# Five instead of four row tiles gathered by their nonzeros, with the row lists laid out on the chip and the order of the late work rewritten

## The chip, the cores and the metric

One of the eight cores of a Trainium2 chip runs the program. Its engines are TensorE (PE; PEld is its weight load), VectorE (DVE), ScalarE (ACT), GpSimd (POOL) and SyncE (SP, which here only issues transfers); each works through its own instructions in order and waits on semaphores. The metric is the device time of one execution in microseconds (us). A profiled execution has a span (first to last instruction) and its own time, a little longer.

## The reference, cut to what matters

`x` is 2048 x 512 and `adj` is 2048 x 2048, with a nonzero diagonal and about two more nonzeros in each row.

```python
h = maximum(layernorm(x), 0)
# 4-bit quantisation: integers, with the scales multiplied back behind the products
support = relu(act_quant(h) @ weight_quant(weight))        # 2048 x 512
x = x + adj @ act_quant(support)                           # the large product
h = maximum(layernorm(x), 0)
x = x + gnn(h, adj, pairs, wq, bq, wk, bk)                 # attention, masked by 1 - adj
```

`mask = (1 - adj).astype(bool)` leaves an entry unmasked only where `adj` is exactly 1. With none such the attention of a row falls on its diagonal alone, so that the second layer adds `h` itself. The kernel counts entries at or above one and runs a general branch if there are any; with the given data it never does.

## The kernel before, in words

Rows of `x`, `support` and `adj` come in 16 tiles of 128 (`T` = 16). The product `adj @ support_q` needs fp32 accuracy, so every chunk of `adj` is split into `hi` (fp16, written by ScalarE, `split_piece` and `split_hi`) and `lo` (`raw - hi` in fp32r, a subtraction on VectorE or GpSimd: `lo_of_piece`, `split_lo`). TensorE multiplies `hi` by the fp16 copy `sup_h` and `lo` by the fp32r copy `sup`.

**First phase.** A software pipeline over the column tiles j. ScalarE rounds the normalised tile (`round_h`, into `h_i`). It has to be turned by 128 x 128 blocks: tiles 0 to 5 (`TURN` = 6) by TensorE (`transposes`, into PSUM), tiles 6 to 15 by a transposing DMA on SP's queue into `h_iT`. VectorE bounds it (`bound_hT`, L1055), TensorE projects it (`support`, L1361), ScalarE rectifies (`relu_sup`), VectorE writes `sup_h` and `sup` (`quantise_sup`, L1059 and L1060). Meanwhile `aggregate_first(j)` (L1374, L1379) adds column tile j to the row tiles 0 to 3, whose chunks of `adj` arrive in 16 pieces of 512 columns. A step of the loop on TensorE is support(j-1), aggregate_first(j-2) and, while tiles are turned there, transposes(j).

**Second phase.** Row tiles 4 to 15 in order. A dense one (`aggregate`) takes 16 matmuls with `hi` and 16 with `lo` (L1435, L1441). The row tiles in `SPARSE`, here 9, 11, 13 and 15, are gathered (`aggregate_picked`): for each, 3 x 128 candidate columns that hold a nonzero, and the tile's own diagonal block. Only 14 matmuls remain (L1409 to L1418).

**The lists of the gathered tiles.** Half-tiles of `adj` are loaded (`load_half`, on ScalarE's queue), VectorE reduces each column over the tile (`flag_half`, L1072), `list_values` gives a nonzero column its number, TensorE turns the values (`list_members`, after the `hi` matmuls of tile 4), and VectorE takes the 48 largest of each of 8 lists per tile by six rounds of max and match-replace (`find`). `find_places` adds the offsets, and `turn_lists` on SP writes the places to DRAM (`at_d`) and reads them back into `at_sb` with another layout. GpSimd then issues three gathers of rows of `adj` (`gather_rows`, L824) and three of rows of `sup_d` (`gather_sup`, L836) per tile, with `second_root` between them. ScalarE makes `high` (fp16, `split_high`; two buffers, so that number n waits until TensorE is done with gathered tile n-2: `wait_used`) and `wide` (`widen`), VectorE makes `rest` (`split_rest`, L1110).

**What follows a row tile.** On VectorE: `residual(t)` adds the product to `x` and takes mean and variance (L1260, L1015, L1020, L1025); GpSimd takes the inverse root (`second_root`, L743); ScalarE rectifies (`relu2`); VectorE writes `result(t)` (L1122); SP stores it. `count_row` sums up the flags for the general branch. The last row tile goes in two column halves (`last_residual`, `last_result`), the second of which uses another PSUM bank and waits for residual 13.

The order on every engine is written out by hand: SP's loads and stores, ScalarE's late list, GpSimd's gathers and roots, VectorE's late list of residual, split and result.

Of the kernel before, what the change touches and what calls it, by code (L numbers as in the profile page):

```python
# [36 lines left out]
SPARSE = (9, 11, 13, 15)  # L37
# [4 lines left out]
def gnn_kernel(nc, x, adj, adj_t, adj_u, adj_g, weight, pairs, wq_t, bq, wk_t, bk, is_pair, sup_d, at_d, out):  # L42
# [13 lines left out]
    TURN = 6  # L56
    AHEAD, FURTHER = 8, 12
# [10 lines left out]
    HALF = CHUNK // 2  # L68
    dense_late = [t for t in range(GT, T) if t not in SPARSE]
    ND = GT + len(dense_late)  # L70
    WIDE = 2
    POOL_LO = [0] + list(range(10, 4 * (GT + 1)))
# [3 lines left out]
    with ctx:  # L76
# [48 lines left out]
        base = sb("base", [P, 1 + 2 * S], F32)  # L125
# [19 lines left out]
        h_iT = over("h_iT", [P, SLOTS, KD, P], I16, w_at + 4 * (D + 8))  # L145
# [3 lines left out]
        narrow = over("narrow", [P, S, BLOCKS * D], F16, w_q_at)  # L149
        rest = over("rest", [P, S, (BLOCKS + 1) * P], F32R, raw_at + (RAW + 1) * CHUNK * 4)  # L150
# [3 lines left out]
        found_at = over("found_at", [P, 2, PICKED], I32, w_at + 4 * SPAN + 4 * PICKED)  # L154
# [29 lines left out]
        second_ln = [(0, GT)] + [(t, 1) for t in range(GT, T)]  # L184
        second_roots = [(0, GT), (4, 4), (8, 2), (10, 2)] + [(t, 1) for t in range(12, T)]
# [10 lines left out]
        base_ready = sem("base_ready")  # L196
# [3 lines left out]
        members_in = sem("members_in")  # L200
        found_ready = sem("found_ready")
        beyond_ready = sem("beyond_ready")
        at_out = sem("at_out")
        at_in = sem("at_in")
# [34 lines left out]
        h_turned = [sem(f"h_turned{b}") for b in range(SLOTS)]  # L239
# [89 lines left out]
        def wait_lo(eng, k):  # L329
            if k <= GT:  # L330
                for p in range(4 * k, 4 * k + 4):
                    wait_lo_piece(eng, p)
            else:
                eng.wait_ge(lo_ready, k - GT)

        def base_at(i):

            return base[:, 1 + S + i:2 + S + i]
# [22 lines left out]
        def picked(n):  # L361

            return raw[:, RAW, n * (BLOCKS + 1) * P:(n + 1) * (BLOCKS + 1) * P]
# [37 lines left out]
        def _(sp):  # L401
# [15 lines left out]
            def load_own(n):  # L417

                t = SPARSE[n]
                sp.wait_ge(flagged, 2 * S)  # L420
                sp.dma_start(picked(n)[:, BLOCKS * P:], adj_t[t, :, t * P:(t + 1) * P]).then_inc(own_in[n], 16)
# [6 lines left out]

            def turn_lists():

                sp.wait_ge(found_ready, 2)
                sp.dma_start(at_d.rearrange("y (q s) -> q y s", s=PICKED), found_at[0:S * LISTS, :, :]).then_inc(at_out, 16)
                sp.wait_ge(at_out, 16)
                for y in range(2):
                    sp.dma_start(at_sb[:, y, :].rearrange("p (n j) -> p n j", j=BLOCKS),
                                 at_d[y].rearrange("(n p j) -> p n j", n=S, j=BLOCKS)).then_inc(at_in, 16)
# [20 lines left out]
            for j in range(TURN, T):  # L457
                wait_h(sp, j)
                if j >= TURN + SLOTS:

                    wait_hT(sp, j - SLOTS)
                sp.dma_start_transpose(h_iT[:, j % SLOTS, :, :], h_i[:, j % SLOTS, :]).then_inc(h_turned[j % SLOTS], 16)
                if j == 11:

                    load_adj(GT)
# [6 lines left out]
            for n in range(S):  # L472
                load_own(n)
            load_adj(GT + 3)
            load_adj(GT + 4)
            turn_lists()
            for k in range(GT + 5, ND):
                load_adj(k)
            for t in range(T - 1):
                store(t)  # L480
# [37 lines left out]
        def _(act):  # L518
# [33 lines left out]
            def round_h(j):  # L552

                act.wait_ge(nb_ready, first_no(j) - EARLY)
                if SLOTS <= j < SLOTS + TURN:
# [69 lines left out]
            for j in range(4, T + 2):  # L625
# [4 lines left out]
                elif 11 <= j < 15:  # L630
                    load_half(act, j - 7)
# [950 lines left out]
```

## Time and the profile before

| | us |
|---|---|
| median of three runs (lowest, highest) | 142.11 (135.99, 142.57) |
| profiled execution: its own time | 137.11 |
| profiled execution: its span | 135.3 |
| busy: PE / DVE / ACT / POOL | 115.7 / 113.2 / 95.9 / 70.7 |
| busy shares of the span | 86% / 84% / 71% / 52% |
| granted TensorE clock, mean | 0.981 |

The profile's page gives busy time by engine, the span in slices, the chain of work that ended last and the costliest groups of instructions. The timeline lists the instructions of an engine in order of time; records of neighbouring instructions overlap a little, so that the distance between two starts is what an instruction costs in a row of them. "Idle before" names what released a waiting instruction.

### The profile page before, as it was taken

The page shows a single profiled execution, that of the slowest core. Times are in us where ns is not written, and L with a number is a line of the kernel's source. Part 1 is how long each engine was busy: PE and PEld are TensorE (multiplying, and loading weights), DVE is VectorE, ACT ScalarE, POOL GpSimd, SP SyncE. Part 2 cuts the span into 40 slices and gives each one's busy share as a digit, 9 for nine tenths or more (in the row PEclk, how much of TensorE's full clock was granted, in tenths as well). Part 3 has the DMA queues.
Part 4 walks back from the last instruction along what each step waited for, and adds up shares of the span by engine and source line. Part 5 has one row for each costly group of instructions (what it writes and reads, how often), then busy time and mean ns, then how long its engine had stood idle before and what let it go on. Part 6 is the DMA issues. An engine that isn't in the chain of part 4 may idle for free.

```text
span 135.3 us, 1932 instructions
## 1 busy us (share of the span) xinstructions
PE 115.7 (86%) x558; PEld 69.5 (51%) x558; DVE 113.2 (84%) x249; ACT 95.9 (71%) x145; POOL 70.7 (52%) x104
## 2 busy tenths in 40 slices
PE   0198999979989699999999999999999999999200
PEld 0195445535543255554757565666747647568200
DVE  0789999858978996994999999999819999999990
ACT  3578787776749979748999997919909949936200
POOL 2464634234841844992000079897987897890120
PEclk9999999999999999999999999999999999999975
DMA  4999999999699999999895499616525433426422
GB/s 113 363 410 402 402 421 385 325 208 214 132 312 296 222 227 302 339 384 406 264 366 202 42 380 425 222 39 224 183 82 163 123 104 136 136 78 233 157 73 97
DMA packets 18288, 32.45 MB, mean 240 GB/s; under 512 B 7841, under 2 KB 10658, under 8 KB 16738
## 3 DMA queue, kind: packets, MB, share of 16 engines
q1 hardware_dynamic: 15730, 24.29, 53.8%
q10 hardware_dynamic: 1584, 5.64, 14.0%
q0 software_dynamic: 960, 2.36, 6.2%
q8 instruction: 6, 0.10, 0.3%
q14 instruction: 8, 0.07, 0.2%
HBM read 24.66 MB, written 6.30 MB: 229 GB/s over the span
## 4 chain that ended last, share of the span: by engine, by line
POOL 25%; DVE 24%; issue 20%; PE 12%; ACT 9%; DMA 7%; DVEq 0%; ACTq 0%; POOLq 0%
POOL narrow L836 8%; POOL lo L755 5%; DVE st L1015 5%; PE acc L1361 5%; POOL raw L824 4%; DVE ring L1122 4%; DVE x_sb L1260 3%; POOL rs L743 3%; ACT junk L540 3%; DMA h_iT<-h_i 3%; DMA w_sb<-weight 3%; ACT z_sup L567 2%; PE acc L1379 2%; PE acc L1374 2%; ACT hi L525 2%
## 5 line engine op out<-in xcount | busy, mean ns | idle before, releaser
L1441 PE MATMUL acc<-sup,lo 128*128 128x512 f32 x128 | 32.0, 402 | 0.0
L1435 PE MATMUL acc<-sup_h,hi 128*128 128x512 f16 x128 | 29.0, 380 | 0.0
L1441 PEld LDWEIGHTS acc<-sup,lo 128*128 128x128 f32 x128 | 24.0, 188 | 5.7
L540 ACT ACTIVATE junk<-raw,below 128x2048 uint8<-128x2048 f32 x12 | 23.9, 1994 | 0.4
L824 POOL DMA_INDIRECT raw<-adj_g,at_sb x12 | 11.9, 993 | 19.1 <-DMA at_sb<-at_d 16.1
L1379 PE MATMUL acc<-sup,lo 128*128 128x512 f32 x64 | 21.5, 447 | 0.3 <-DVE sup L1060 0.3
L836 POOL DMA_INDIRECT narrow<-sup_d,at_sb x12 | 19.4, 1619 | 3.7 <-issue 3.7
L1435 PEld LDWEIGHTS acc<-sup_h,hi 128*128 128x128 f16 x128 | 11.9, 98 | 15.4 <-issue 2.1
L1015 DVE BATCH_NORM_STATS2 st<-x_sb 128x6 f32<-128x512 f32 x29 | 19.4, 686 | 0.4
L1361 PE MATMUL acc<-w_q,h_qT 128*128 128x512 bf16 x64 | 16.4, 381 | 2.8 <-DVE h_qT L1055 2.7
L1374 PE MATMUL acc<-sup_h,hi 128*128 128x512 f16 x64 | 17.1, 380 | 0.6 <-DVE sup_h L1059 0.6
L1115 DVE TENSOR_TENSOR lo<-raw,hi 128x2048 fp32r<-128x2048 f32 x7 | 16.0, 2281 | 1.8 <-ACT hi L532 1.8
L755 POOL TENSOR_TENSOR lo<-raw,hi 128x512 fp32r<-128x512 f32 x11 | 13.2, 1213 | 5.9 <-ACT hi L525 5.9
L532 ACT ACTIVATE hi<-raw 128x2048 f16<-128x2048 f32 x7 | 13.3, 1902 | 3.6 <-PE acc L1379 2.4
L743 POOL TENSOR_TENSOR rs<-ve,minus_half 128x2 f32<-128x2 f32 (+2 forms) x16 | 12.5, 782 | 6.4 <-DVE ve L1025 6.1
L567 ACT ACTIVATE z_sup<-acc,cn 128x512 int16<-128x512 f32 x16 | 10.9, 682 | 6.6 <-PE acc L1361 6.6
L1379 PEld LDWEIGHTS acc<-sup,lo 128*128 128x128 f32 x64 | 11.8, 189 | 4.8 <-DVE sup L1060 0.9
L559 ACT ACTIVATE h_i<-x_sb,nb,rs 128x512 int16<-128x512 f32 x14 | 11.1, 806 | 3.5 <-POOL nb L786 3.5
L1122 DVE SCALAR_TENSOR_TENSOR ring<-ring,rs,x_sb 128x512 f32<-128x512 f32 x15 | 10.7, 752 | 3.5 <-POOL rs L743 3.5
L583 ACT ACTIVATE wide<-narrow 128x1536 fp32r<-128x1536 f16 x4 | 6.0, 1488 | 10.5 <-DMA narrow<-sup_d,at_sb 10.5
L589 ACT ACTIVATE ring<-x_sb,mv 128x512 f32<-128x512 f32 x15 | 10.0, 710 | 3.6 <-DVE ve L1025 2.6
L525 ACT ACTIVATE hi<-raw 128x512 f16<-128x512 f32 x20 | 12.3, 617 | 0.0
(117 smaller groups left out, 152.9 us busy)
## 6 DMA issues: line engine op xcount, KB each, us to landing
raw<-adj_t SPq DMA_DIRECT2D x11, 1024.0 KB, 8.2
raw<-adj_t ACTq DMA_DIRECT2D x8, 512.0 KB, 5.5
out<-ring SPq DMA_DIRECT2D x15, 256.0 KB, 2.6
x_sb<-x SPq DMA_DIRECT2D x3, 1024.0 KB, 14.3
sup_d<-sup_h SPq DMA_DIRECT2D x4, 512.0 KB
w_sb<-weight SPq DMA_DIRECT2D x4, 258.0 KB, 4.0
raw<-adj_t ACTq DMA_DIRECT2D x1, 1024.0 KB, 5.2
x_sb<-x SPq DMA_DIRECT2D x1, 512.0 KB, 6.1
```

The costliest lines, as they stand in the source:

```text
L540: nc.scalar.activation(junk[:, :], raw[:, k % RAW, :], ACT.Relu, bias=below[:, :], accum_out=screen[:, k:k + 1]).then_inc(screened, 1)
L743: nc.gpsimd.tensor_tensor(rs[:, a:a + m], ve[:, a:a + m], minus_half[:, 0:m], ALU.pow).then_inc(r_ready, 1)
L755: nc.gpsimd.tensor_tensor(lo[:, k % PARTS, cols], raw[:, k % RAW, cols], hi[:, k % PARTS, cols], ALU.subtract).then_inc(lo_by_pool, 1)
L824: nc.gpsimd.indirect_dma_start(picked(n)[:, j * P:(j + 1) * P], None, adj_g, bass.IndirectOffsetOnAxis(ap=at_sb[:, 0, n * BLOCKS + j:n * B ...
L836: nc.gpsimd.indirect_dma_start(narrow[:, n, j * D:(j + 1) * D], None, sup_d, bass.IndirectOffsetOnAxis(ap=at_sb[:, 1, n * BLOCKS + j:n * B ...
L1015: return nc.vector.bn_stats(st[:, t, :], x_sb[:, t, :])
L1122: nc.vector.scalar_tensor_tensor(ring[:, t % RING, :], ring[:, t % RING, :], rs[:, t:t + 1], x_sb[:, t, :], ALU.mult, ALU.subtract).then_i ...
L1361: ins = nc.tensor.matmul(ps_S[j % 2][:, :], h_qT[:, j % 2, k * P:(k + 1) * P], w_q[:, k, :], start=(k == 0), stop=(k == KD - 1))
L1374: nc.tensor.matmul(acc[t][:, :], part(hi, k % PARTS, at), sup_h[:, j, :], start=(j == 0), stop=False)
L1379: ins = nc.tensor.matmul(acc[t][:, :], part(lo, k % PARTS, at), sup[:, j, :], start=False, stop=(j == T - 1))
L1435: nc.tensor.matmul(bank[:, cols], part(hi, k % PARTS, j), sup_h[:, j, cols], start=(j == 0), stop=False)
L1441: ins = nc.tensor.matmul(bank[:, cols], part(lo, k % PARTS, j), sup[:, j, cols], start=False, stop=(j == T - 1))
```

## The change

Row tile 14 joins the gathered ones, so that tiles 13, 14 and 15 are all gathered. There are five tiles' lists, ten half loads and ten flag steps. Gathered rows and places have four buffers (`TAKEN`), and the fifth tile waits for the first to be used; `high` still has two. All tiles are turned on TensorE, and the transposing DMAs go. The way of the lists through DRAM goes too: TensorE copies each list to the partitions that need it (`spread_lists`, five small matmuls inside tile 5) and VectorE picks and offsets the places (`list_offsets`, `place_lists`). Every `raw - hi` subtraction on VectorE becomes a scalar_tensor_tensor. The first `hi` and `lo` pieces run a step ahead, GpSimd takes pieces 8 and 9 and the whole `lo` of tile 5 as well, and starts most of its pieces only when VectorE has written a given `sup`. The second roots come in fewer groups, and the late orders on SP, ScalarE, GpSimd and VectorE are rewritten. Hunks that only rename, allocate or index are left out below.

```diff
-SPARSE = (9, 11, 13, 15)
+SPARSE = (9, 11, 13, 14, 15)
...
-    WIDE = 2
-    POOL_LO = [0] + list(range(10, 4 * (GT + 1)))
+    WIDE, TAKEN = 2, 4
+    POOL_LO = [0] + list(range(8, 4 * (GT + 1)))
+    PACED = {10: (8,), 12: (9, 10)} if POOL_LO[1] == 8 else {12: (10,)}
+    PACED_TO = 11
...
-        second_ln = [(0, GT)] + [(t, 1) for t in range(GT, T)]
-        second_roots = [(0, GT), (4, 4), (8, 2), (10, 2)] + [(t, 1) for t in range(12, T)]
+        second_ln = [(0, 2), (2, 2)] + [(t, 1) for t in range(GT, T)]
+        second_roots = [(0, GT), (4, 4), (8, 4)] + [(t, 1) for t in range(12, T)]
...
@@ SP @@
-            for j in range(TURN, T):
-                wait_h(sp, j)
...
-                sp.dma_start_transpose(h_iT[:, j % SLOTS, :, :], h_i[:, j % SLOTS, :]).then_inc(h_turned[j % SLOTS], 16)
...
-            for n in range(S):
+            for n in range(TAKEN):
                 load_own(n)
...
-            turn_lists()
...
             for t in range(T - 1):
+                if t == 6:
+                    load_own(4)
                 store(t)
...
@@ ScalarE, first phase, step j @@
-                if j < T - 2:
+                if j < 7:
                     split_piece(j)
-                elif j <= T:
-
-                    split_piece(2 * j - T + 2)
+                elif j == 7:
+                    split_piece(7)
+                    split_piece(8)
+                elif j < T - 2:
+                    split_piece(j + 1)
...
@@ ScalarE, end of the late order @@
             split_high(2)
             widen(2)
             screen_ones(10)
+            relu2(8)
+            relu2(9)
             relu2(10)
-            relu2(11)
-            screen_ones(11)
             split_high(3)
             widen(3)
+            split_high(4)
+            relu2(11)
+            widen(4)
             relu2(12)
...
@@ GpSimd @@
-            for p in POOL_LO[1:]:
-                lo_of_piece(p)
+                for p in PACED.get(a, ()):
+                    pool.wait_ge(sup_ready, p)
+                    lo_of_piece(p)
...
+            for p in range(PACED_TO, 4 * (GT + 1)):
+                pool.wait_ge(sup_ready, min(p, T))
+                lo_of_piece(p)
+            for q in range(4):
+                wait_hi(pool, GT + 1)
+                cols = slice(q * PIECE, (q + 1) * PIECE)
+                nc.gpsimd.tensor_tensor(lo[:, (GT + 1) % PARTS, cols], raw[:, (GT + 1) % RAW, cols],
+                                        hi[:, (GT + 1) % PARTS, cols], ALU.subtract).then_inc(lo_five, 1)
...
             gather_rows(1)
             gather_sup(1)
-            second_root(1)
             gather_rows(2)
             gather_sup(2)
-            second_root(2)
+            second_root(1)
             gather_rows(3)
             gather_sup(3)
+            gather_rows(4)
+            second_root(2)
+            gather_sup(4)
...
@@ VectorE @@
             def bound_hT(j):
-                if j < TURN:
-                    dve.wait_ge(hqT_in_psum, j + 1)
-                    turned = psT_i[j % 2]
-                else:
-                    dve.wait_ge(h_turned[j % SLOTS], 16 * ((j - TURN) // SLOTS + 1))
+                dve.wait_ge(hqT_in_psum, j + 1)
...
+            def place_lists():
+                dve.wait_ge(offsets_ready, 2)
+                dve.wait_ge(lists_spread, 1)
+                chain(nc.vector.tensor_tensor(of_turn[:, :, :],
+                                              acc[7][:, 0:S * PICKED].rearrange("p (k u) -> p k u", u=DEEP),
+                                              turn[:, :].unsqueeze(1).to_broadcast([P, S * BLOCKS, DEEP]), ALU.mult))
+                chain(nc.vector.tensor_reduce(placed[:, :], of_turn[:, :, :], AX_X, ALU.add))
+                nc.vector.tensor_tensor(at_sb[:, 0, :].rearrange("p (n j) -> p n j", j=BLOCKS),
+                                        placed.rearrange("p (n j) -> p n j", j=BLOCKS),
+                                        list_base[:, 2:2 + S].unsqueeze(2).to_broadcast([P, S, BLOCKS]),
+                                        ALU.add).then_inc(at_ready, 1)
+                nc.vector.tensor_scalar(at_sb[:, 1, :], placed[:, :], list_base[:, 1:2], None, ALU.add).then_inc(at_ready, 1)
...
-                nc.vector.tensor_tensor(rest[:, n, :], picked(n), high[:, n % 2, :],
-                                        ALU.subtract).then_inc(rest_ready, 1)
+                nc.vector.scalar_tensor_tensor(rest[:, n % TAKEN, :], picked(n), 1.0, high[:, n % 2, :],
+                                               ALU.mult, ALU.subtract).then_inc(rest_ready, 1)
...
             quantise_sup(7)
             lo_of_piece(7)
+            flag_half(0)
             normalise(first_no(13), stats(13))
             bound_hT(9)
             quantise_sup(8)
-            lo_of_piece(8)
-            flag_half(0)
+            flag_half(1)
+            list_offsets()
             stats(14)
             bound_hT(10)
             quantise_sup(9)
-            lo_of_piece(9)
             normalise(first_no(15), stats(15))
-            flag_half(1)
+            flag_half(2)
...
@@ VectorE, end of the late order @@
             residual(10)
+            split_rest(2)
             residual(11)
+            split_rest(3)
+            split_rest(4)
+            count_row()
             result(8)
...
             result(9)
             result(10)
             result(11)
+            residual(12)
+            residual(13)
+            residual(14)
+            last_residual(T - 1)
             result(12)
             result(13)
...
             result(14)
             dve.wait_ge(last_var, 1)
             last_result(T - 1)
...
@@ TensorE @@
+            def spread_lists():
+                pe.wait_ge(found_ready, 1)
...
+                for n in range(S):
+                    ins = nc.tensor.matmul(acc[7][:, n * PICKED:(n + 1) * PICKED], spread[rows, n, :], found_16[rows, :],
+                                           start=True, stop=True)
...
-                    if t == GT:
-                        list_members()
-                    wait_lo(pe, k)
+                        if t == GT and j == 4:
+                            list_members()
+                        if t == GT + 1 and j == 8:
+                            spread_lists()
...
-                if j < TURN:
+                if j < T:
                     aggregate_first(j - 2, range(GT // 2))
                     transposes(j)
```

## Rows read from the trace of the kernel before

**Rows 1.** Timeline of TensorE: start us, length us, engine, line, operation, tiles, [idle before].

```profile
22.40 1.04 PE L1361 MATMUL acc<-w_q,h_qT 128*128 128x512 bf16 x4
...
25.30 1.04 PE L1361 MATMUL acc<-w_q,h_qT 128*128 128x512 bf16 x4
...
53.36 1.04 PE L1361 MATMUL acc<-w_q,h_qT 128*128 128x512 bf16 x4
...
56.02 1.04 PE L1361 MATMUL acc<-w_q,h_qT 128*128 128x512 bf16 x4
...
61.14 3.63 PE L1435 MATMUL acc<-sup_h,hi 128*128 128x512 f16 x16
...
64.70 0.29 PE L1390 MATMUL acc<-ident,value 128*32 128x128 bf16 x2
...
116.83 3.63 PE L1435 MATMUL acc<-sup_h,hi 128*128 128x512 f16 x16
```

**Rows 2.** Waits: who waited for what: us in total, times, longest.

```profile
PE acc L1361 <- DVE h_qT L1055: 2.7, 4, 1.2
```

**Rows 3.** Windows: stretch, busy us (count) of PE, PEld, DVE, ACT, POOL; clock, DMA.

```profile
61.10:97.00 35.90, 35.90 (x163) 22.48 (x162) 32.88 (x64) 31.16 (x34) 16.62 (x15) 1.00 0.72 257
```

**Rows 4.** Timeline of VectorE from count_row to its last result.

```profile
123.37 0.14 DVE L1288 TENSOR_SCALAR beyond<-beyond 128x1 f32<-128x1 f32 x1
...
130.92 0.88 DVE L1133 SCALAR_TENSOR_TENSOR ring<-ring,rs,x_sb 128x256 f32<-128x256 f32 x2
```

**Rows 5.** Timeline of VectorE in the first phase.

```profile
21.70 0.42 DVE L1055 TENSOR_SCALAR h_qT<-acc 128x512 bf16<-128x512 int16 x1
...
22.59 0.68 DVE L1066 TENSOR_TENSOR lo<-raw,hi 128x512 fp32r<-128x512 f32 x1
...
41.70 0.69 DVE L1066 TENSOR_TENSOR lo<-raw,hi 128x512 fp32r<-128x512 f32 x1
...
44.58 0.28 DVE L1055 TENSOR_SCALAR h_qT<-h_iT 128x512 bf16<-128x512 int16 x1
```

**Rows 6.** Timelines of VectorE and GpSimd: pieces subtracted on GpSimd beside sup_h.

```profile
55.15 0.98 DVE L1059 TENSOR_SCALAR sup_h<-z_sup 128x512 f16<-128x512 int16 x1 [0.19 <-ACT z_sup L567]
...
55.95 5.13 POOL L755 TENSOR_TENSOR lo<-raw,hi 128x512 fp32r<-128x512 f32 x4
```

**Rows 7.** Timeline of GpSimd: gathers.

```profile
78.11 1.24 POOL L824 DMA_INDIRECT raw<-adj_g,at_sb  x1 [16.09 <-DMA at_sb<-at_d]
...
82.17 3.01 POOL L836 DMA_INDIRECT narrow<-sup_d,at_sb  x1 [0.30 <-issue]
...
91.78 0.95 POOL L824 DMA_INDIRECT raw<-adj_g,at_sb  x1 [0.30 <-issue]
```

**Rows 8.** Timeline of VectorE: members taken, places.

```profile
65.64 0.41 DVE L1088 CAST members<-acc 32x256 f32<-32x256 bf16 x1
...
71.83 0.24 DVE L1101 TENSOR_SCALAR found_at<-found,base 32x48 int32<-32x48 f32 x1
```

**Rows 9.** Timeline of VectorE beside the gathers: residual, split_lo, four results, split_rest.

```profile
80.29 0.74 DVE L1260 SCALAR_TENSOR_TENSOR x_sb<-acc,cn,x_sb 128x512 f32<-128x512 f32 x1
...
82.09 2.28 DVE L1115 TENSOR_TENSOR lo<-raw,hi 128x2048 fp32r<-128x2048 f32 x1
...
90.36 2.80 DVE L1122 SCALAR_TENSOR_TENSOR ring<-ring,rs,x_sb 128x512 f32<-128x512 f32 x4 [0.20 <-POOL rs L743]
...
93.09 0.68 DVE L1110 TENSOR_TENSOR rest<-raw,high 128x512 fp32r<-128x512 f32 x1
```

**Rows 10.** DMA issues: engine queue, operation, count, median us to landing.

```profile
raw<-adj_g,at_sb POOLq DMA_INDIRECT x12, 3.2
```

**Rows 11.** Timelines of ScalarE and VectorE: hand-over, high.

```profile
61.39 1.91 ACT L532 ACTIVATE hi<-raw 128x2048 f16<-128x2048 f32 x1 [2.39 <-PE acc L1379]
...
87.54 0.61 ACT L576 ACTIVATE high<-raw 128x512 f16<-128x512 f32 x1
...
63.43 2.29 DVE L1115 TENSOR_TENSOR lo<-raw,hi 128x2048 fp32r<-128x2048 f32 x1 [1.79 <-ACT hi L532]
```

## What the change should do to the time

> **What bounds the kernel now.** I read the page first: TensorE and VectorE are both busy for some 85% of the span, so neither share decides anything. The chain of waits ends in VectorE's last residuals and results. The timelines then tell the stages apart. Up to 61.14 us TensorE runs the first phase, in steps; a step without turns costs 56.02 - 53.36 = 2.66 us, one with four turns on TensorE 25.30 - 22.40 = 2.90 [rows 1]. Between 25.30 and 61.14 it loses time, most of all to the bounded turned tile, which comes by the transposing DMA [rows 2]. From 61.14 on TensorE has no gap [rows 3], and it starts tile 14 at 116.83, 55.69 us after tile 4 [rows 1]. Behind that VectorE is the one that is late: from count_row at 123.37 it works without a gap to 130.92 + 0.88 = 131.80 [rows 4]. The last store and the end of the program follow: the span ends at 135.3, the execution has 137.11. I keep these 5.3 us behind VectorE's end. My sum is against 137.11, which lies 5.0 under the median of the runs shown and 1.1 over the lowest.
>
> **First phase.** Tiles 6 to 15 are now turned on TensorE. From 25.30, ten steps of 2.90 come to 54.3, a step of 2.66 to 57.0, and the last aggregation (eight of a step's twelve large matmuls, 1.8) to 58.7 [rows 1]. That is 2.4 earlier than before, and the floor. VectorE takes some of it back. Between the boundings of tiles 8 and 9 it now has bound and sup, 22.59 - 21.70 = 0.89, and a lo piece, statistics with their aggregation, and a flag half, 44.58 - 41.70 = 2.88: together 3.77 against a step of 2.90 [rows 5]. A turned tile is there 0.9 before its step ends (a third of the 2.66), of which bounding takes 0.42, so some 0.4 is cover. That leaves a stall of 0.5, and about 0.3 in each of the next two steps, which hold a flag half, statistics and either list_offsets or an aggregation; afterwards there is a flag half alone and room. The bounding itself reads PSUM in 0.42 instead of 0.28 [rows 5], inside this cover. So TensorE starts tile 4 at 59.8. The lower bound is 58.7. For the upper one: GpSimd's pieces can hold up sup_h, which took 0.98 beside four pieces of 5.13 / 4 = 1.28 [rows 6]; the pieces now start when a sup is written, beside a flag half, which should spare most. Three steps hit for a piece less the cover would put tile 4 at 62.4. I take the low half, since only pieces 8 to 10 share their steps with the other new work.
>
> **Moved with it.** SP loses ten transposes and the list's three DMAs; the loads queued behind them go out earlier. The load of tile 4's chunk goes to ScalarE's queue in step 12, one step before the pieces that read it; a late landing delays pieces 16 to 19, which no matmul needs before tile 4, but also relu_sup 14 and 15, which stand behind them on ScalarE. ScalarE waits for flags before load_half as before. SP's load_own(4) sits between two stores and is wanted ten us later. GpSimd's constants for the spread fall in steps in which it was idle. ScalarE gets a fifth high and widen and gives up a dense split and a screen. I cost these at nothing; without the cover the late chunk would add its lateness to the start of tile 4.
>
> **The lists.** Before, the first gather waited until 78.11 [rows 7]. Now list_members comes after five of the sixteen hi matmuls of tile 4; with the same find stretch, 71.83 - 65.64 = 6.2 [rows 8], the lists are found at 67.6. TensorE reaches the spread after nine matmuls of tile 5, at 69.1, so it does not stall; five small matmuls cost about 0.3, as two turns did, and at most 1.1, five large ones at 3.63 / 16 [rows 1]. place_lists is four chained operations, between 0.6 (four at 0.14 [rows 4]) and 2.7 (four lo pieces of 512 columns at 0.68 [rows 5]); I take 1.2, since two of them have 240 columns and two 15. The gathers start at about 71, and VectorE's late list too.
>
> **The gathers.** One took 3.01 when it fell on a split_lo, 0.95 otherwise, with 0.30 between two [rows 7, 9]. Four results, of the kind that all subtractions now take, ran from 90.36 to 93.09, and the gather at 91.78 inside them took 0.95 [rows 7, 9]. I take 1.25 for every one: four tiles of 7.5, two roots of 1.2, three more, so that the rows of the fifth tile are issued at 107.5 and land 3.2 later [rows 10], at 110.7. The Trainium skill, page "SBUF — State Buffer", section "SBUF: two separate sides", says that a VectorE operation with two SBUF inputs takes the port that it shares with GpSimd, against a GpSimd operation that reads SBUF. By that the new form would hold a gather up just as the old one; the row at 91.78 speaks against it, and what it would cost stands under the rivals.
>
> **The end.** Tile 14's dense 32 matmuls leave TensorE, about 5.3 us of its work net. I do not count them, since the last part of VectorE is tied to another point. high has two buffers, so split_high(4) waits until TensorE is done with gathered tile 13, and VectorE's split_rest(4) waits for that, with count_row, results 8 to 11 and residuals 12 to 14 queued behind it. TensorE ends tile 13 at 59.8 + 55.69 + 0.3 = 115.8 (the same tiles precede it as before). Then: release 61.39 - 61.14 = 0.25, high 0.61, hand-over 63.43 - 63.30 = 0.13 [rows 1, 11], rest 0.68 [rows 9]: 117.5. Behind it: the 131.80 - 123.37 = 8.43 of before [rows 4], which hold count_row, residual 14, the last tile and three results; two more residuals of 82.09 - 80.29 = 1.80, and four more results of (93.09 - 90.36) / 4 = 0.68 [rows 9]. That is 8.43 + 3.60 + 2.73 = 14.76, and VectorE ends at 132.2. Before it ended at 131.80: +0.4, of which -1.3 is the phase, +0.3 the spread, and the rest that 16.4 us now follow tile 13 instead of 15.0.
>
> Would VectorE wait there? From 71 on it has twelve residuals at 1.80, five subtractions at 2.28, eight results at 0.68, four rests at 0.68 [rows 9]: 41 us, so it arrives near 112 and idles some 4.5. This is cover: VectorE's own delays up to that size cost nothing, and neither do the gains of an earlier start or of dropping two split_lo. The rows of tile 15, there at 110.7, have 5 us of cover as well. The sup rows of tile 15 wait behind the root of tiles 8 to 11, which waits for residual 11; they land near 119, and VectorE comes to the last tile at 127. TensorE's second half of tile 15 waits for residual 13 near 124, and residual 14 covers it.
>
> **Rivals.** (a) *The new order pays in full*: split_rest(4) does not wait for tile 13 in effect, and VectorE runs through: 71 + 41 + 0.7 + 14.8 = 127.5, time 132.9. For it: TensorE has the room. Against it: the buffer count; VectorE cannot pass a wait. (b) *The first phase gives nothing back*: VectorE in steps 8 to 11 or GpSimd's pieces put tile 4 at 61.1 or later; then 138.9, and above 139.85 (2%) from 62.1 on. For it the held sup_h [rows 6]; against it the pacing. (c) *The gathers stay held up*, slower: each of the five subtractions stretches a gather by up to 3.01 - 0.95 = 2.06, in all up to 10.3. With 8.0 to 10.3 of it the rows of tile 15 land at 118.7 to 121 instead of 110.7; the cover of 5.3 is spent, and split_high(4) with all that follows moves by 2.7 to 5.0: 140.2 to 142.5. It decides from 5.3 of stretch, and is beyond 2% from 7.6. For it: that the old form did so; against it the gather at 91.78.
>
> **How the numbers follow.** 137.11 + 0.4 = 137.5. The forecast (0.62) spans a start of tile 4 between 58.7 and 61.1, so 136.4 to 138.9, all within 2%, which is about what a measurement of this kernel can tell from no change. (b) 0.13, a little under half of it within 2%; (c) 0.13, slower; (a) and gains I do not see, 0.12, faster. Together: faster 0.12, same 0.68, slower 0.20. The range reaches from 135.0 (136.4 less the 1.1 by which the lowest run lies under the profiled one, and 0.3 for the small durations) to 142.6, the top of (c) and of the runs shown; it leaves out (a) and the tails.
>
> **What would show it.** TensorE starting tile 4 near 59.8, with short waits for h_qT in steps 9 to 11; the first gather near 71, every gather at 0.95 also beside a subtraction; VectorE idle for 4 to 6 us ahead of the fifth split_rest, released by ScalarE's high, which TensorE's tile 13 released; then 14.8 us of VectorE without a gap. I am wrong if VectorE comes to that split_rest later than 117, or if the wait is released before tile 13 ends.

## The result, and the profile after

The changed kernel takes 141.12 us (median of 10 runs, 140.28 to 141.72) against 136.45 for the kernel before (median of 10, 135.73 to 142.57). The ratio is 1.035, 95% interval 1.031 to 1.039: slower. Disturbed runs, slower at the same work, are left out of every ratio. The profiled execution of the changed kernel has 141.19 us and a span of 139.4, so against the 137.11 on which the prediction's sum was made 4.1 us were lost.

First TensorE's timeline (start us, length us, engine, line, operation, tiles, count, [idle before <- releaser]). L1393 stands for L1361 of before, L1480 for L1435, L1452 to L1461 are the gathered tiles.

```profile
38.35 1.04 PE L1393 MATMUL acc<-w_q,h_qT 128*128 128x512 bf16 x4 [0.69 <-DVE h_qT L1071]
41.61 1.04 PE L1393 MATMUL acc<-w_q,h_qT 128*128 128x512 bf16 x4 [0.19 <-DVE h_qT L1071]
44.86 1.04 PE L1393 MATMUL acc<-w_q,h_qT 128*128 128x512 bf16 x4 [0.20 <-DVE h_qT L1071]
...
58.41 1.04 PE L1406 MATMUL acc<-sup_h,hi 128*128 128x512 f16 x4 [0.88 <-DVE sup_h L1075]
...
62.02 1.25 PE L1480 MATMUL acc<-sup_h,hi 128*128 128x512 f16 x5
...
64.12 0.29 PE L1422 MATMUL acc<-ident,value 128*40 128x128 bf16 x2 [0.84 <-DVE value L1096]
...
118.86 0.39 PE L1452 MATMUL acc<-sup_h,high 128*128 128x512 f16 x1
...
125.57 0.82 PE L1455 MATMUL acc<-narrow,high 128*128 128x256 f16 x3 [4.64 <-DMA narrow<-sup_d,at_sb]
```

Tile 4 starts at 62.02, later than the 61.14 of before [rows 1], although no tile waits for a transposing DMA any more. Inside tile 4 TensorE now waits 0.84 for the values of the lists. It is done with gathered tile 13 (and starts tile 14) at 118.86. In the last tile it stands for 4.64 us until the gathered support rows land.

The timelines of VectorE and ScalarE at the end, same columns:

```profile
119.80 0.69 DVE L1143 SCALAR_TENSOR_TENSOR rest<-raw,high 128x512 fp32r<-128x512 f32 x1 [4.85 <-ACT high L570]
...
134.18 0.88 DVE L1166 SCALAR_TENSOR_TENSOR ring<-ring,rs,x_sb 128x256 f32<-128x256 f32 x2
```

```profile
56.73 0.63 ACT L521 ACTIVATE hi<-raw 128x512 f16<-128x512 f32 x1 [2.51 <-DMA raw<-adj_t]
...
119.13 0.63 ACT L570 ACTIVATE high<-raw 128x512 f16<-128x512 f32 x1 [2.31 <-PE acc L1461]
```

VectorE idles 4.85 us ahead of the fifth split_rest, for ScalarE's `high`, which waited for TensorE (L1461, the last matmuls of tile 13). From 120.40 it then works without a gap to 134.18 + 0.88 = 135.06 (131.80 before, [rows 4]).

Put together, span to span: start of tile 4 +0.88 (62.02 against 61.14); from there to the end of gathered tile 13, 118.86 - 62.02 = 56.84 against the 55.69 that the same tiles took before [rows 1], +1.15, of which 0.84 is the wait for the values; from there to VectorE's end 16.20 against 131.80 - 116.83 = 14.97, +1.23; and from VectorE's end to the end of the span 4.3 against 3.5, +0.84. Sum 4.1. The prediction had the third item (+1.4) and 0.3 of the second; it gave the first the other sign (-1.3) and the fourth nothing.

### The profile page after: what moved, and what is told of

It reads as the page before. It is cut to its first block, busy times and chain, and to the rows that moved or that the text cites. A ratio compares the mean times of both kernels' runs of the same rounds, so it can differ in the third digit from the quotient of the medians.

```text
span 139.4 us, 2014 instructions
## 1 busy us (share of the span) xinstructions
PE 114.6 (82%) x579; PEld 68.7 (49%) x579; DVE 112.1 (80%) x255; ACT 94.3 (68%) x143; POOL 81.4 (58%) x113
## 4 chain that ended last, share of the span: by engine, by line
PE 52%; DVE 23%; DMA 7%; ACT 4%; issue 4%; DVEq 0%; ACTq 0%
PE acc L1493 18%; PE acc L1480 17%; DMA raw<-adj_t 7%; PE acc L1393 5%; DVE st L1036 4%; DVE most L1088 4%; PE acc L1411 3%; PE acc L1406 3%; DVE ring L1155 3%; ACT z_sup L561 2%; ACT hi L521 2%; PE acc L1461 2%; DVE x_sb L1289 1%; PE acc L1455 1%; DVE sup L1076 1%
## 5 line engine op out<-in xcount | busy, mean ns | idle before, releaser
L1480 PE MATMUL acc<-sup_h,hi 128*128 128x512 f16 x112 | 25.7, 380 | 0.0
L843 POOL DMA_INDIRECT raw<-adj_g,at_sb x15 | 20.0, 1335 | 8.8 <-DVE at_sb L1138 4.8
L1493 PEld LDWEIGHTS acc<-sup,lo 128*128 128x128 f32 x112 | 21.1, 188 | 5.0
L759 POOL TENSOR_TENSOR lo<-raw,hi 128x512 fp32r<-128x512 f32 x13 | 15.3, 1190 | 12.9 <-DVE sup L1076 10.5
L536 ACT ACTIVATE junk<-raw,below 128x2048 uint8<-128x2048 f32 x11 | 21.9, 1990 | 0.2
L1406 PE MATMUL acc<-sup_h,hi 128*128 128x512 f16 x64 | 18.8, 380 | 1.2 <-DVE sup_h L1075 1.2
L855 POOL DMA_INDIRECT narrow<-sup_d,at_sb x15 | 16.9, 1127 | 4.5 <-issue 4.5
L1393 PE MATMUL acc<-w_q,h_qT 128*128 128x512 bf16 x64 | 16.4, 381 | 1.1 <-DVE h_qT L1071 1.1
L1480 PEld LDWEIGHTS acc<-sup_h,hi 128*128 128x128 f16 x112 | 10.2, 98 | 13.1 <-issue 1.9
L528 ACT ACTIVATE hi<-raw 128x2048 f16<-128x2048 f32 x6 | 11.4, 1902 | 7.5 <-PE acc L1493 5.6
L1411 PEld LDWEIGHTS acc<-sup,lo 128*128 128x128 f32 x64 | 11.8, 189 | 5.2 <-issue 1.4
L577 ACT ACTIVATE wide<-narrow 128x1536 fp32r<-128x1536 f16 x5 | 7.4, 1483 | 8.2 <-DMA narrow<-sup_d,at_sb 8.2
L1088 DVE TENSOR_REDUCE most<-raw 128x8 f32<-128x1024 f32 x10 | 12.0, 1212 | 0.0
```

The lines of the kernel that those rows point to most:

```text
L536: nc.scalar.activation(junk[:, :], raw[:, k % RAW, :], ACT.Relu, bias=below[:, :], accum_out=screen[:, k:k + 1]).then_inc(screened, 1)
L759: nc.gpsimd.tensor_tensor(lo[:, k % PARTS, cols], raw[:, k % RAW, cols], hi[:, k % PARTS, cols], ALU.subtract).then_inc(lo_by_pool, 1)
L843: nc.gpsimd.indirect_dma_start(picked(n)[:, j * P:(j + 1) * P], None, adj_g, bass.IndirectOffsetOnAxis(ap=at_sb[:, 0, n * BLOCKS + j:n * B ...
L855: nc.gpsimd.indirect_dma_start(narrow[:, n % TAKEN, j * D:(j + 1) * D], None, sup_d, bass.IndirectOffsetOnAxis(ap=at_sb[:, 1, n * BLOCKS + ...
L1088: nc.vector.tensor_reduce(most[:, n // 2, n % 2 * T // 2:(n % 2 + 1) * T // 2], half_place(n).rearrange("p (k i) -> p k i", i=P), AX_X, AL ...
L1393: ins = nc.tensor.matmul(ps_S[j % 2][:, :], h_qT[:, j % 2, k * P:(k + 1) * P], w_q[:, k, :], start=(k == 0), stop=(k == KD - 1))
```

## The experiments

Eleven kernels, each timed beside the kernel before on the same chip. Line numbers of kernels with cut subtractions are 3 higher from `result` on. Unless said otherwise an edit stands on the changed kernel. They were timed in three batches on different chips, so that a few tenths of a microsecond between kernels of different batches are not resolved by the medians.

**The late chunk.** The prediction costed the later load of tile 4's chunk at nothing, while ScalarE's row at 56.73 waits for it 2.51 us.

```diff
-                if j in (8, 12):
+                if j in (8, 10):      # load tile 4's chunk two steps earlier
```

> The changed kernel with one line moved: ScalarE issues the load of tile 4's chunk in step 10 instead of 12. In the changed kernel's profile ScalarE waits 2.5 us for that chunk (it lands 9.7 us after its issue), sup of tiles 14 and 15 comes late, TensorE starts tile 4 at 62.0 instead of the 59.8 forecast, and list_members waits 0.8 for flags that are late for the same reason. Theory A (the late chunk ate the gain of the first phase): the wait is gone, tile 4 starts at 59.8 to 60.8, list_members waits under 0.3, and since the end hangs on tile 13 the time falls by 1.7 to 2.5, to about 139.0. Rival B (VectorE's lateness or the load's share of the DMA engines is what counts, and an earlier issue only moves the wait to another load): under 0.7 gained, above 140.4.

139.88 us (139.26 to 140.2), ratio 1.025 [1.018, 1.031]: 1.24 less than the changed kernel. TensorE's timeline of this kernel:

```profile
61.32 1.25 PE L1480 MATMUL acc<-sup_h,hi 128*128 128x512 f16 x5
...
62.89 0.29 PE L1422 MATMUL acc<-ident,value 128*40 128x128 bf16 x2 [0.32 <-DVE value L1096]
```

Both waits shrink: the start of tile 4 comes 0.70 earlier (although this profile's first phase ran 0.36 late: from the last step to tile 4 it is 4.48 us instead of 5.53) and the wait for the values falls from 0.84 to 0.32. So the late chunk cost twice: through relu_sup 14 and 15, which stand behind its pieces on ScalarE and so hold `sup_h` and the end of the first phase, and through the lists, whose last flag halves stand behind the last `sup` on VectorE. The gain stays below the expected 1.7 to 2.5, because the waits for `h_qT` in the steps around 38 to 45 us are still there: the ten steps take 31.04 us again. Another edit takes a part of them:

```diff
             flag_half(1)
-            list_offsets()
...
                 find(r)
+            list_offsets()
             place_lists()
```

> The kernel with the early chunk (139.88) and list_offsets, 0.7 us of VectorE, moved from step 9 of the first phase into VectorE's wait for the spread lists, which takes 1.6. Theory A (VectorE's work between two boundings makes TensorE's waits in steps 10 to 11, as the forecast had it): the steps of 3.26 and 3.47 shrink by 0.3 to 0.7 in all and the time falls by 0.3 to 0.8. Rival B (GpSimd's pieces hold VectorE's sup and make those waits): no change, within 0.2.

On top of the chunk's edit 139.17 us (138.73 to 139.61), ratio 1.020 [1.009, 1.031]: 0.7 less again in the medians, with ranges that overlap; tile 4 starts at 60.73, and the steps of 3.26 and 3.47 us are now 2.89 and 3.27, as expected if VectorE's work makes them. In VectorE's step of the change, list_offsets was 0.7 us of new work in a step that was already full; behind `find` it lies in a wait that VectorE has anyway.

**The gathers.** The prediction took a gather at 1.25 us everywhere, because one beside four results had taken 0.95 [rows 7, 9]. GpSimd's timeline of the changed kernel, then VectorE's:

```profile
74.33 1.26 POOL L843 DMA_INDIRECT raw<-adj_g,at_sb  x1 [4.76 <-DVE at_sb L1138]
75.89 0.96 POOL L843 DMA_INDIRECT raw<-adj_g,at_sb  x1 [0.30 <-issue]
77.15 2.87 POOL L843 DMA_INDIRECT raw<-adj_g,at_sb  x1 [0.30 <-issue]
...
106.50 0.96 POOL L843 DMA_INDIRECT raw<-adj_g,at_sb  x1 [0.31 <-issue]
107.77 1.89 POOL L843 DMA_INDIRECT raw<-adj_g,at_sb  x1 [0.30 <-issue]
```

```profile
76.92 2.28 DVE L1148 SCALAR_TENSOR_TENSOR lo<-raw,hi 128x2048 fp32r<-128x2048 f32 x1
...
106.49 2.34 DVE L1148 SCALAR_TENSOR_TENSOR lo<-raw,hi 128x2048 fp32r<-128x2048 f32 x1
```

The gather of 2.87 ends at 80.02, 0.82 after the subtraction beside it (79.20); the one of 1.89 ends at 109.66, 0.83 after the subtraction that runs to 108.83. So it waits for the end of VectorE's one instruction and does most of its 0.95 behind it. The gather at 106.50, which starts within 0.01 us of the subtraction, is not held: it takes 0.96. Two runs separate the instruction's form from its length. First the old form put back:

```diff
-                nc.vector.scalar_tensor_tensor(lo[:, k % PARTS, :], raw[:, k % RAW, :], 1.0, hi[:, k % PARTS, :],
-                                               ALU.mult, ALU.subtract).then_inc(lo_ready, 1)
+                nc.vector.tensor_tensor(lo[:, k % PARTS, :], raw[:, k % RAW, :], hi[:, k % PARTS, :],
+                                        ALU.subtract).then_inc(lo_ready, 1)
```

(and the same in `lo_of_piece` and `split_rest`).

> The changed kernel with VectorE's subtractions (lo pieces, split_lo, split_rest) as tensor_tensor again. Theory A (both forms have two SBUF inputs and hold a gather alike): gathers beside a split_lo stay at 1.9 to 2.9, their mean changes by less than 0.1, and the time stays within 0.4 of 141.1. Rival B, which the prediction took (only tensor_tensor holds gathers): the gathers get longer by 5 us or more in all, the rows of tile 15 land after 124 and the time rises by 2 or more.

141.27 us (140.82 to 141.75), ratio 1.038 [1.027, 1.049]: the changed kernel's time. GpSimd's timeline:

```profile
76.11 0.96 POOL L843 DMA_INDIRECT raw<-adj_g,at_sb  x1 [0.30 <-issue]
77.38 2.86 POOL L843 DMA_INDIRECT raw<-adj_g,at_sb  x1 [0.31 <-issue]
```

Beside the old form 2.86, beside the new one 2.87. Then the new form cut into four instructions of 512 columns:

```diff
-                nc.vector.scalar_tensor_tensor(lo[:, k % PARTS, :], raw[:, k % RAW, :], 1.0, hi[:, k % PARTS, :],
-                                               ALU.mult, ALU.subtract).then_inc(lo_ready, 1)
+                for q in range(4):
+                    cols = slice(q * PIECE, (q + 1) * PIECE)
+                    ins = nc.vector.scalar_tensor_tensor(lo[:, k % PARTS, cols], raw[:, k % RAW, cols], 1.0,
+                                                         hi[:, k % PARTS, cols], ALU.mult, ALU.subtract)
+                ins.then_inc(lo_ready, 1)
```

> The changed kernel with each of VectorE's five subtractions of 2048 columns cut into four of 512 (0.6 each, so 0.2 more for a tile). Theory A (one VectorE subtraction holds a gather until that instruction ends): a gather takes at most 1.6 beside them instead of 1.9 to 2.9, the rows of tile 15 are issued by 112 instead of 117.3 and its sup rows land by 124 instead of 125.5. By the wait for tile 13 alone the time stays within 0.4 of 141.1. Rival B (late gathers alone bound the end): it falls by 1.5 or more. Rival C (the hold is not by instruction): the gathers stay stretched to 2 to 3 us.

141.06 us (140.99 to 141.14), ratio 1.035 [1.030, 1.041]: no change of the time, but of the gathers. The groups of instructions by line, of this kernel and then of the changed kernel's page (busy us, mean ns):

```profile
L843 POOL DMA_INDIRECT raw<-adj_g,at_sb x15 | 15.7, 1048 | 8.8 <-DVE at_sb L1138 4.8 <-issue 4.1
```

```profile
L843 POOL DMA_INDIRECT raw<-adj_g,at_sb x15 | 20.0, 1335 | 8.8 <-DVE at_sb L1138 4.8
```

The longest gather beside a cut subtraction takes 1.42. The rows of tile 15 are now all issued by 112.4 (117.3 in the changed kernel), and yet VectorE idles as long ahead of the fifth split_rest, now 5.30 us:

```profile
119.88 0.69 DVE L1143 SCALAR_TENSOR_TENSOR rest<-raw,high 128x512 fp32r<-128x512 f32 x1 [5.30 <-ACT high L570]
```

So the gathers were held, as rival (c) had it, and this alone cost nothing, since the wait for tile 13 ended at the same point.

**The fifth split_rest.** It is taken out of the way, and the gathers are left as they are:

```diff
             split_rest(3)
-            split_rest(4)
-            count_row()
+            residual(12)
             result(8)
...
             result(11)
-            residual(12)
+            split_rest(4)
+            count_row()
             residual(13)
```

(with ScalarE's relu2(11) ahead of split_high(4)).

> The changed kernel with VectorE's split_rest(4) and count_row moved behind residual 12 and results 8 to 11, and ScalarE's relu2(11) ahead of split_high(4). Theory A (only the wait of split_rest(4) for tile 13 bounds the end): VectorE fills most of its idle 4.9 us and the time falls by 2.0 to 3.5, to about 138.4. Theory B (the sup rows of tile 15, gathered behind held-up gathers, land at 125.5 and tie last_residual to nearly the same point): the idle time ahead of split_rest goes, a wait of last_residual for TensorE's tile 15 takes its place, and the time falls by 0.2 to 0.8, to about 140.6. I expect B.

140.60 us (140.07 to 140.9), ratio 1.031 [1.025, 1.038]: only 0.5 less. The waits of VectorE in its late part:

```profile
117.14 0.75 DVE L1289 SCALAR_TENSOR_TENSOR x_sb<-acc,cn,x_sb 128x512 f32<-128x512 f32 x1 [2.30 <-PE acc L1493]
127.86 0.48 DVE L1300 SCALAR_TENSOR_TENSOR x_sb<-acc,cn,x_sb 128x256 f32<-128x256 f32 x1 [0.99 <-PE acc L1461]
129.81 0.48 DVE L1300 SCALAR_TENSOR_TENSOR x_sb<-acc,cn,x_sb 128x256 f32<-128x256 f32 x1 [0.75 <-PE acc L1461]
```

The 4.85 become 2.30 at tile 12 and 1.74 at the halves of tile 15, which TensorE now gives last: it waits until 125.30 for the support rows, which the held gathers issue late. Both edits together:

> Both together: split_rest(4) and count_row later, and the subtractions in four pieces. If the wait for tile 13 and the late gathers are two bounds that lie at nearly the same point, neither edit alone gains over 0.8 and both together gain 2.0 to 3.0, to about 138.6. If one of them alone is the bound, this is no better than that edit alone.

138.19 us (138.09 to 138.3), ratio 1.014 [1.009, 1.020]: 2.9 less, where the one alone gave 0.1 and the other 0.5. That is what two bounds at nearly the same point look like. A further edit tests the bound of tile 13 from another side. With the subtractions cut, a third buffer for `high` and no change of order:

```diff
-        high = over("high", [P, 2, (BLOCKS + 1) * P], F16, w_i_at + CHUNK)
+        high = over("high", [P, 3, (BLOCKS + 1) * P], F16, w_at + 5120)
...
-                if n >= 2:
-                    wait_used(act, n - 2)
+                if n >= 3:
+                    wait_used(act, n - 3)
```

> The changed kernel with the subtractions in four pieces (141.06 by itself) and a third buffer for high, so that split_high(4) waits for gathered tile 11 instead of 13; no order is changed. Theory A (the two buffers make the wait for tile 13): the idle time of 5.3 us ahead of split_rest(4) shrinks to about 1 to 2, released by the gathered rows or the root of tiles 8 to 11, and the time falls by 2.5 to 4.0, to about 137.8. Rival B (VectorE would wait there for something else anyway, or the tail is set by TensorE's tile 15): under 1.0 gained.

136.90 us (135.85 to 138.1), ratio 1.005 [1.000, 1.010]: 4.2 less than the cut alone, a little over the expectation. VectorE's wait there shrinks from 5.30 to a fraction:

```profile
114.65 0.69 DVE L1143 SCALAR_TENSOR_TENSOR rest<-raw,high 128x512 fp32r<-128x512 f32 x1 [0.24 <-ACT high L570]
```

This shows the prediction's mechanism of the end: the buffer count, and so gathered tile 13, times the last part of VectorE.

**The last stores.**

```diff
             residual(13)
+            result(12)
             residual(14)
+            result(13)
             last_residual(T - 1)
-            result(12)
-            result(13)
             result(14)
```

> The changed kernel with one edit: VectorE writes results 12 and 13 ahead of the last tile's residual instead of behind it. Theory (stores): in the changed kernel the last tile's store queues behind the stores of tiles 12 to 14, 4.3 us from VectorE's last instruction to the end against 3.5 before; with the edit 3.5 again, so 140.3 (140.0 to 140.7), -0.8. Rival (ACT): ScalarE makes the first half of these results behind the widening of tile 15's gathered support rows, which lands late; VectorE then waits ahead of result 12 and the residual of tile 15 is held behind it: 141.1 to 143.

140.65 us (140.19 to 142.14), ratio 1.034 [1.028, 1.041]: 0.5 less in the medians, inside the scatter. In the profiled execution VectorE ends at 134.97, the span at 138.6: 3.6 us behind it instead of 4.3. That agrees with stores of tiles 12 to 14 standing in front of the last one, by one profile; the times alone do not settle it. Nor do the other profiles: the eight kernels that keep the three results straight ahead of the last one end 3.4 to 4.5 us behind VectorE (3.75 with the old form of the subtraction, 3.44 with the third buffer), the four that move two of them 3.4 to 3.6. So the order alone does not set this time.

**All edits at once.** Chunk early, list_offsets late, subtractions cut, ScalarE's relu2(11) ahead of split_high(4), and the end in the order residual 11, split_rest(3), count_row, results 8 to 11, residual 12, split_rest(4), residual 13, result 12, residual 14, result 13, last_residual, result 14:

> The changed kernel with all that the runs so far point to: the chunk of tile 4 loaded in step 10, the five subtractions in four pieces, list_offsets in VectorE's wait for the spread lists, and the end of VectorE's order as residual 11, split_rest(3), count_row, results 8 to 11, residual 12, split_rest(4), residual 13, result 12, residual 14, result 13, last_residual, result 14. From 138.2 with pieces and a later split_rest: 1.2 for the chunk, some 0.4 for list_offsets, 1.0 for count_row and up to 1.8 for the results in the idle time before residual 12, 0.8 for stores that no longer stand in front of the last one. About 133.4, between 132.6 and 135.0, below the kernel before. If the end hung on anything but these waits (the gathers' landing, TensorE's clock), it would stay above 136.5.

135.74 us (10 runs, 135.4 to 136.22), ratio 0.998 [0.993, 1.003]: level with the kernel before, over the expected 132.6 to 135.0 and under the 136.5 of its rival. Four rows of this kernel show what was missed, from the timelines of GpSimd, TensorE, ScalarE and VectorE in turn:

```profile
111.77 1.41 POOL L747 TENSOR_TENSOR rs<-ve,minus_half 128x4 f32<-128x4 f32 x1 [1.65 <-DVE ve L1046]
113.38 1.00 POOL L855 DMA_INDIRECT narrow<-sup_d,at_sb  x1 [0.20 <-issue]
```

```profile
121.07 0.82 PE L1458 MATMUL acc<-narrow,high 128*128 128x256 f16 x3 [2.32 <-DMA narrow<-sup_d,at_sb]
```

```profile
121.05 1.48 ACT L577 ACTIVATE wide<-narrow 128x1536 fp32r<-128x1536 f16 x1 [3.47 <-DMA narrow<-sup_d,at_sb]
```

```profile
123.17 0.75 DVE L1158 SCALAR_TENSOR_TENSOR ring<-ring,rs,x_sb 128x512 f32<-128x512 f32 x1 [2.90 <-ACT ring L583]
```

The root of tiles 8 to 11 waits on GpSimd for tile 11's variance, and tile 15's support gathers are queued behind it. Their rows land at 121; ScalarE stands at the widening until then, and result 12, which I had moved forward, needs what ScalarE does behind it. So the root goes behind the gathers, and what waits for it follows:

```diff
-            second_root(2)
             gather_sup(4)
+            second_root(2)
...
+            residual(12)
             result(8)
...
             result(11)
-            residual(12)
             split_rest(4)
```

(with ScalarE's split_high(3) and widen(3) ahead of relu2(8)).

> The kernel e6_order with the roots of tiles 8 to 11 issued behind tile 15's support gathers, on VectorE the residual of tile 12 ahead of results 8 to 11, on ScalarE the fourth gathered tile's halves ahead of them. In e6_order the root waited 1.65 us for tile 11's variance with the three gathers queued behind it, their rows landed at 121.0, TensorE waited 2.32 us for them, and ScalarE's widening stood ahead of result 12, for which VectorE waited 2.90 us. Theory (the queue behind the root): the rows land at about 117.5, TensorE runs through tile 15, the 2.90 us go and about 1 us of waiting comes ahead of residual 12: 133.7 (133.0 to 134.6). Rival (the fifth gathered tile's buffer): split of the fifth tile still waits for tile 13, and later work on VectorE moves only its wait: 135.0 to 136.5.

135.02 us (134.81 to 135.14), ratio 0.991 [0.987, 0.995]. TensorE no longer waits for gathered rows, and VectorE's 2.90 are gone, but it gives back 1.76 instead of the expected 1 ahead of residual 12:

```profile
115.38 0.75 DVE L1292 SCALAR_TENSOR_TENSOR x_sb<-acc,cn,x_sb 128x512 f32<-128x512 f32 x1 [1.76 <-PE acc L1496]
...
119.86 0.68 DVE L1143 SCALAR_TENSOR_TENSOR rest<-raw,high 128x512 fp32r<-128x512 f32 x1
```

The direction is the theory's, the size is not: 0.7 gained where some 2 were expected. The time lies at the lower end of the rival's 135.0 to 136.5, but the rival's cause is not there: VectorE takes the fifth split_rest at 119.86 without a wait, and the dense tile 12, not gathered tile 13, is what it waited for. With the third `high` buffer, the fifth split_rest ahead of count_row again, and ScalarE's split_high(4) ahead of relu2(8):

> e11_root_late with a third buffer for the halves of gathered tiles, and with it the fifth subtraction ahead of the residual of tile 12. Theory: VectorE has work wherever it waited in e6_order; from 111.60 it has 16.1 us of it, ends at 127.7 to 128.7, and 3.4 us of last store and 1.75 us around the span follow: 132.9 to 133.9, 2 to 3% below the kernel before. Rival: TensorE, not VectorE, is the bound of the end then (its clock falls at the last tile), 134 to 135.5.

134.61 us (6 runs, 134.34 to 135.52), ratio 0.989 [0.985, 0.993]: 1.1% below the kernel before, and the lowest median here, 0.4 under the last one's and inside the scatter; the expected 132.9 to 133.9 it misses by 0.7. VectorE's only wait in its late part:

```profile
115.34 0.75 DVE L1292 SCALAR_TENSOR_TENSOR x_sb<-acc,cn,x_sb 128x512 f32<-128x512 f32 x1 [1.04 <-PE acc L1496]
```

TensorE's last dense tile ends there. Behind it VectorE runs without a gap to 128.18 + 0.88 = 129.06, and the span ends at 132.7. The end is thus VectorE's work again, 13.7 us of it behind tile 12. The time also falls into the rival's 134 to 135.5, but not for the rival's reason, a fallen clock of TensorE: the granted clock was 1.00 up to its last matmul, and VectorE waited for no later tile. What the expectation missed is mostly the 1.04.

## Why the prediction was right or wrong

The range held the time, the forecast did not come true: 141.19 against 137.5 in the profiled execution, slower, with the whole interval of the ratio above 3%. That the range held it is luck in part: its top came from rival (c) and the highest run of the kernel before, and (c) is not what moved the time.

- **First phase: wrong by 2.2.** Forecast 59.8 for tile 4, measured 62.02. The floor was right: 25.44 + 10 steps of 2.90 + 2.66 + 1.8 would be 58.9. Over it lie the steps: from 25.44 to the last one at 56.49 they take 31.05 instead of 29.0, 2.0 over, where I had allowed 1.1. The three steps that I had named took 1.6 over (3.80, 3.26 and 3.25 instead of 2.90), two earlier ones 0.2 each. And 0.88 is the wait for `sup_h` of the last tiles. So of the 2.2 some 0.9 are a mis-sized stall of the right kind, 0.88 are the chunk of the next item, and the rest is a start 0.14 later and small terms.
- **"I cost these at nothing": the step that failed.** The text names the right chain (a late chunk delays relu_sup 14 and 15) and takes its cover for granted without a landing time. The load, issued at 47.01, is used at 56.73, and it delayed the lists too: 0.88 and 0.84, of which the earlier load gave back 1.24.
- **Spread and tiles 4 to 13: right but for that wait.** 56.84 against 55.69 + 0.3; the excess of 0.85 is the 0.84. The first gather starts at 74.33 instead of 71: of the 3.3, 2.2 are tile 4's start and 0.84 the values again.
- **Gathers: wrong, and without effect alone.** A gather was held by the new subtractions just as by the old. The five beside subtractions took 2.87, 2.01, 2.50, 2.38 and 1.89, 6.9 us over 0.95 in all, which is past the 5.3 from which rival (c) was to decide; it did not, since the 5.3 were counted against an end of tile 13 at 115.8, which came at 118.86. The Trainium skill, page "SBUF — State Buffer", section "SBUF: two separate sides", says that of a VectorE operation with two SBUF inputs and a GpSimd operation that reads SBUF whichever starts first takes the shared port "for the whole instruction". By that both forms hold a gather and only a shorter instruction holds it less; the traces agree (2.86 beside the old form, 2.87 beside the new, at most 1.42 beside cut ones). The row at 91.78 [rows 7] misled me because the results beside it are instructions of 0.68, not of 2.28.
- **The end: right.** VectorE idle 4.85 (forecast 4 to 6), released by ScalarE's `high` and that by TensorE's tile 13; from there to its end 135.06 - 120.40 = 14.66 (forecast 14.76). But two bounds lay at this point, not one with 5 us of cover: the rows and support rows of tile 15 came so late that moving the one bound showed the other. Neither sign of being wrong appeared (VectorE came to that split_rest at 114.95, and tile 13 released it): both watched the end, while the loss lay ahead of it and behind it.
- **5.3 us behind VectorE's end: 0.84 too low.** Three results now stand straight ahead of the last one; that their stores hold its store is argued, not shown, as kernels with the same order ended 3.4 to 4.5 us behind VectorE.
- **Rivals.** (b) came true in its number (tile 4 at 62.02, about its price for 2%), but only in part by its cause, since 0.88 of it is the chunk's. (c) came true in its rows: the gathers were held. That the time lies in its 140.2 to 142.5 is chance, as letting the gathers through left 141.06. Running them as alternatives hid that they could fall together. Rival (a), the order pays in full, did not come true: with a third buffer, cut subtractions, another place for one root, an earlier chunk and the other moves above the same five gathered tiles give 134.61, still above its 132.9.

The sum closes: 2.22 (tile 4) + 0.85 (values) + 0.84 (stores) - 0.2 (two small terms of the end) = 3.7 = 141.19 - 137.5. Of this the earlier chunk gave back 1.24 and the later list_offsets 0.7; why the stores took 0.84 longer, and the rest of the steps' excess, stay open.

## What to carry to other kernels

Give each load that an edit moves a landing time of its own, and each instruction queued behind its user too; "covered" is a subtraction of two times, not a word. Before calling slack cover, look for the second arrival at the same point: here each repair alone gave 0.1 to 0.5 us and both together 2.9. In a queue worked in order, put what waits for late data (a root, a widening) behind what others need early.

## What the runs showed of the hardware

How long a GpSimd gather is held depends on the length of the one VectorE instruction that runs when it is issued: beside 2048 columns (2.28 us) it ended 0.82 to 0.87 us behind that instruction, in either form, and four instructions of 512 columns, 2.5 us together, let it through within 1.42.

TensorE's clock fell during its wait for the gathered rows. Windows of the changed kernel (stretch and its length, busy us and count of PE, PEld, DVE, ACT, POOL; granted clock, DMA share, GB/s), then one of the last version:

```profile
117.00:121.00 4.00, 3.94 (x18) 2.23 (x17) 1.14 (x6) 1.25 (x2) 3.48 (x4) 1.00 0.18 50
121.00:125.50 4.50, 0.00 (x0) 0.00 (x0) 4.40 (x9) 0.00 (x0) 1.67 (x2) 0.71 0.56 181
125.50:130.10 4.60, 3.99 (x17) 3.09 (x17) 4.29 (x13) 3.36 (x4) 1.61 (x3) 0.50 0.28 108
```

```profile
119.00:122.00 3.00, 2.04 (x18) 1.70 (x15) 2.90 (x7) 0.99 (x2) 0.22 (x1) 1.00 0.87 323
```

After 4.64 us without a matmul the granted clock was 0.50, the lower level of 1.2 GHz, for the rest of tile 15. In the last version, where TensorE had waited 0.67 us at most before its last matmuls, it stayed at 1.00 (2.4 GHz). The last three matmuls, of 256 columns each, show what this means:

```profile
129.20 0.84 PE L1461 MATMUL acc<-wide,rest 128*128 128x256 f32 x3
```

```profile
121.19 0.52 PE L1464 MATMUL acc<-wide,rest 128*128 128x256 f32 x3
```

0.84 us at the lower level (changed kernel), 0.52 at the upper (last version). In the changed kernel VectorE was busy with older work meanwhile and never waited for them; in the run with the fifth split_rest moved, its 0.75 ahead of the last half of tile 15 follows these slower matmuls.
